# Twelve weight casts moved from ScalarE to GpSimd, and 52 more zero products on TensorE

**Profile.** One profiled execution on the slowest core, in us unless ns is written; L12 is line 12 of the kernel. 1 busy time (PEld: TensorE's weight loads), 2 busy tenths in 40 slices (PEclk: granted clock), 3 DMA queues, 4 the chain that ended last, 5 costly groups with the idle time before them and its releaser, 6 DMA issues.

```text
span 409.3 us, 11449 instructions; the slowest of 8 cores (405.6 to 409.3 us)
## 1 busy us (share of the span) xinstructions
PE 362.5 (89%) x4312; PEld 264.4 (65%) x4312; DVE 317.4 (78%) x758; ACT 294.4 (72%) x729; POOL 170.4 (42%) x116
## 2 busy tenths in 40 slices
PE   0999689999989899989998997998888988998997
PEld 0664366766768687668777885466666764665666
DVE  4779998999974668999688666999774558997952
ACT  1567499776997997986575583797793777966853
POOL 2499764797479589762000058200060260000000
PEclk9999899999998999999999998999996999999999
DMA  6984662442836646463000015620030000000000
GB/s 150 294 256 119 172 195 98 123 139 75 287 105 206 198 119 187 141 198 117 2 2 2 3 55 130 156 76 2 2 105 2 2 0 2 2 2 2 2 2 27
DMA packets 11781, 38.42 MB, mean 94 GB/s; under 512 B 1303, under 2 KB 2768, under 8 KB 11728
## 3 DMA queue, kind: packets, MB, share of 16 engines
q1 hardware_dynamic: 11728, 37.69, 30.8%
HBM read 37.42 MB, written 0.26 MB: 92 GB/s over the span
## 4 chain that ended last, share of the span: by engine, by line
PE 41%; DVE 23%; ACT 13%; POOL 9%; issue 6%; DMA 4%; SPq 2%; DVEq 0%; ACTq 0%; POOLq 0%
PE bank L584 9%; PE bank L586 7%; PE bank L585 7%; PE bank L664 5%; DVE turned L1158 5%; PE bank L817 5%; DVE neg_max L1350 5%; POOL ff_w L1545 4%; DMA staging<-in_w 4%; ACT probs L1065 4%; PE bank L786 2%; POOL self_w L1545 2%; PE bank L861 2%; ACT ff_w L933 1%; ACT L1115 1%
## 5 line engine op out<-in xcount | busy, mean ns | idle before, releaser
L1065 ACT ACTIVATE probs<-bank,neg_max 128x256 f32<-128x256 f32 (+1 forms) x256 | 83.3, 413 | 19.1 <-DVE neg_max L1350 18.3
L1567 POOL TENSOR_TENSOR rstd<-var_eps,minus_half 128x1 f32<-128x1 f32 x24 | 13.1, 549 | 150.6 <-DVE var_eps L1170 149.1
L1158 DVE TENSOR_TENSOR turned<-bank,turned 128x512 f16<-128x512 f32 (+1 forms) x96 | 63.8, 681 | 5.6 <-ACT turned L1076 5.1
L664 PE MATMUL bank<-zeros 128*128 128x512 f16 x218 | 62.6, 403 | 0.0
L1350 DVE TENSOR_REDUCE neg_max<-bank 128x2 f32<-128x512 f32 (+1 forms) x96 | 57.0, 612 | 5.7 <-PE bank L803 2.1
L817 PE MATMUL bank<-ident,probs 128*128 128x128 f32 (+1 forms) x384 | 56.3, 280 | 5.3 <-DVE ff_w L1256 3.5
L1076 ACT CAST turned<-bank 128x512 f16<-128x512 f32 (+1 forms) x96 | 54.5, 592 | 5.5 <-PE bank L817 5.0
L817 PEld LDWEIGHTS bank<-ident,probs 128*128 128x128 f32 (+1 forms) x384 | 42.5, 144 | 12.6 <-ACT probs L1065 5.4
L1545 POOL TENSOR_TENSOR cross_w<-staging,cross_w 128x1024 f16<-128x1024 f32 (+1 forms) x21 | 43.8, 2085 | 15.3 <-ACT cross_w L933 13.4
L1545 POOL TENSOR_TENSOR self_w<-staging,self_w 128x1024 f16<-128x1024 f32 x18 | 38.3, 2128 | 28.0 <-ACT self_w L933 27.6
L1545 POOL TENSOR_TENSOR ff_w<-staging,ff_w 128x1024 f16<-128x1024 f32 x18 | 38.3, 2130 | 15.6 <-ACT ff_w L933 14.4
(11 more groups left out here) (203 smaller groups left out, 1118.7 us busy)
## 6 DMA issues: line engine op xcount, KB each, us to landing
staging<-in_w SPq DMA_DIRECT2D x58, 512.0 KB, 5.7
staging<-in_mod_w SPq DMA_DIRECT2D x11, 512.0 KB, 4.3
x<-in_x SPq DMA_DIRECT2D x1, 256.0 KB, 2.7
staging<-in_w SPq DMA_DIRECT2D x1, 256.0 KB, 4.3
out_dram<-x SPq DMA_DIRECT2D x2, 128.0 KB, 1.7
cond<-in_cond SPq DMA_DIRECT2D x1, 128.0 KB, 5.6
cos_t<-in_cos_t SPq DMA_DIRECT2D x1, 128.0 KB, 6.9
sin_t<-in_sin_t SPq DMA_DIRECT2D x1, 128.0 KB, 7.8
```

The lines of the kernel that those rows point to most:

```text
L664: nc.tensor.matmul(banks[b][:], zeros[:, 0:P], zeros[:], start=True, stop=True)
L1065: last = nc.scalar.activation(probs[:, n % PROBS, r * w:(r + 1) * w], bank(name, k)[:, r * w:(r + 1) * w], ACT.Exp, bias=neg_max[:, n % 4, ...
L1158: return nc.vector.tensor_tensor(o, src, high, ALU.subtract)
```

**Timings so far.**

| what | value |
|---|---|
| median of 3 runs | 412.85 us (411.52 to 418.11) |
| profiled execution, its own time | 411.26 us |
| its span on the slowest core (core 4) | 409.3 us (405.6 to 409.3 over the cores) |
| TensorE matmul busy | 362.5 us (89%), 4312 matmuls, 218 rows of them zero products |
| VectorE busy | 317.4 us (78%) |
| ScalarE busy | 294.4 us (72%) |
| GpSimd busy | 170.4 us (42%), 116 instructions |
| chain that ended last | PE 41%, DVE 23%, ACT 13%, POOL 9%, issue 6%, DMA 4% |

**Computes.**

```python
x = _L0_xcond_ref(x, cond_1024, ctx_768, ...)           # 16 heads of 64, rotary positions
x = _L1_xcond_ref(x, cond_1024[:, None, :], ctx_768, ...) # 16 heads of 64, gated feed-forward
x = _L2_xcond_ref(x, cond_1024, ctx_768, ...)           # 16 heads of 16
x = _L3_xcond_ref(x, ctx_768, cond_1024, ...)           # 16 heads of 16
# layer 2, for one:
h1 = _modulate(_ln(x), sh_msa, sc_msa)
q, k, v = jnp.split(h1 @ W_qkv + b_qkv, 3, axis=-1)
x = x + (_attend(_heads(q), _heads(k), _heads(v)) @ W_proj + b_proj)
...
hidden = jax.nn.gelu(h3 @ W_fc1 + b_fc1, approximate=True)
x = x + (hidden @ W_fc2 + b_fc2)
```

**Modification.** ScalarE skips the casts of every chunk from number 55 on, and GpSimd makes them itself, straight ahead of its subtraction of the same chunk, after the same waits. Of the last fifteen chunks twelve are weights (the feed-forward of layer 2, and all of layer 3) and are affected; the other three are modulation chunks, which have no cast. The operation lists of ScalarE and GpSimd keep their order. In TensorE's list the order of the work is kept too, but the number of zero products goes from 210 to 262 in the list, in front of 18 operations: 13 more before `Ta204`, 9 more before `Hg0104` (the first transpose of stage g; `Z001` becomes `Z010`), 5 more before `Wh001`, 4 before `Rd201`, 3 each before `Wa203`, `kd102` and `Hj0001`, 2 before `Wb310`, and one each before ten others.

```diff
+POOL_CASTS = 55
...
-Of01 Of11 Of21 Of00 Of31 Of10 Of20 Of30 Z001 Hg0104 Z213 Hg0021 kg015 qg010 vg014 kg001 vg002 qg005 Z604 Sg0101
+uf112 Hf0010 uf014 gf015 gf000 uf001 gf102 uf105 Of01 Of11 Of21 Of00 Of31 Of10 Of20 Of30 Z010 Hg0104 Z213 Hg0021
...
             for name in ACT_ORDER:
                 if name[0] == "c":
+                    if int(name[1:]) >= POOL_CASTS:
+                        continue
                     wait_read(CHUNKS[int(name[1:])])
                     high_weights(CHUNKS[int(name[1:])])
                     continue
...
+            def wait_read(c):
+
+                if c[1] < 3:
+                    return
+                for name in readers_of(STAGES[c[1] - 3], c[2]):
+                    pool.wait_ge(product_made, made(name))
+                if c[1] == 5:
+                    pool.wait_ge(queries_turned, len(QUERIES_TURNED))
+                    wait_taken(pool, "z" + list(KEYS_TURNED)[-1][1:])
+
+            def high_weights(c):
+                pool.wait_ge(chunk_in[slot_of(c)], chunk_arrived(c))
+                nc.gpsimd.tensor_copy(chunk_out(c, HI), staged(c)).then_inc(weights_high, 1)
+
...
             for name in POOL_ORDER:
                 if name[0] == "c":
+                    if int(name[1:]) >= POOL_CASTS:
+                        wait_read(CHUNKS[int(name[1:])])
+                        high_weights(CHUNKS[int(name[1:])])
                     low_weights(CHUNKS[int(name[1:])])
                     continue
```

More of the change, by code:

```diff
@@ L100 @@
 PE_TEXT = """
[L101 to L115, removed]
@@ L126 @@
-Rk003 Tk210 Wk012 Z601 Wk114 Ok00 Tk315 Wk213 Z705 Wk312 Z701 Hl0041 Rk010 Z604 Ok01 fl005 fl103 Hl0120 Z610 Ol00
-fl011 Ol10 fl114 Ol20 Ol01 Ol30 Ol11 Ol21 Ol31
+Z606 qa000 Z601 ka001 ka012 xa003 ya004 qa105 ya010 ka101 xa102 ka113 qa015 Sa0041 ya100 ya112 qa113 va011 Sa2045
+xa113 Z602 va111 xa014 va000 Ta003 Ta102 Z613 Ta204 Z601 va100 Ta305 Sa4032 Wa004 Z603 Ra000 Ta404 Wa103 Sa0151 Oa00
+Ra100 Ta503 Sa6024 Oa10 Ta010 Ta115 Nb001 Z703 Wa203 Sa2115 Ra202 Ta603 Wa010 Ta704 Oa20 Ta212 Sa4110 Ta315 Z704
@@ new lines @@
+Ra014 Z703 Sa6102 Wa301 Kb103 Ta415 Ta514 Ra301 Oa01 Wa110 Ta614 Oa30 Ta712 Wa211 Ra110 Kb005 Ra211 Vb104 Wa312 Oa11
+Hb0050 zb103 Ra312 Z601 Oa21 zb001 Oa31 qb004 qb102 Vb000 Z601 xb005 Hb0131 Z601 xb104 Z606 Sb002 Sb105 Z603 qb010
+qb114 Sb301 Tb003 xb012 Tb105 Sb200 Tb304 xb111 Wb102 Wb005 Sb013 Tb201 Rb100 Sb112 Rb005 Z601 Wb304 Z601 Sb211
+Wb202 Rb304 Tb010 Tb113 Rb202 Ob00 Tb215 Sb314 Wb111 Ob10 Wb013 Wb210 Ob20 Rb015 Ob30 Rb112 Rb213 Tb314 Z703 Ob01
+Z002 Wb310 Z101 Hc0015 Z401 Ob11 Ob21 Rb314 fc003 Ob31 fc102 Ke100 Ke001 Ve005 Oc00 Hc0143 Oc10 Oc20 Ve102 Oc30
@@ new lines @@
+fc011 fc113 Z702 Hd0045 Oc01 Oc11 Oc21 Z203 kd102 Oc31 vd101 qd103 kd004 Hd0150 vd002 qd001 kd014 qd010 vd015 Sd0032
+Sd2014 kd110 Z602 qd115 Td003 vd111 Td100 Td205 Sd4023 Z601 Wd001 Td300 Sd6045 Rd001 Z601 Td402 Wd100 Td501 Od00
+Rd103 Sd0104 Td602 Td705 Z702 Wd201 Od10 Sd4135 Z701 Td014 Td110 Z704 Rd201 Wd302 Z703 Ch005 Sd2121 Rd300 Td413
+Td514 Od20 Od30 Sd6105 Wd014 Td212 Td311 Z701 Wd213 Vh005 Rd014 Td610 Td713 Rd212 Wd111 Od01 Wd314 Rd110 Kh003
+He0012 Rd314 Od11 Od21 Od31 Z601 qe100 qe004 He0112 Se200 Z602 Se004 Z601 qe011 Te202 Te000 qe114 Se011 Se112 We000
@@ new lines @@
+Z601 Se314 Te011 Se210 Re002 Z604 We011 Te112 Se104 Re011 Oe00 We200 Te312 We111 Te214 Te100 Re111 Oe01 Se302 We214
+We100 We311 Oe11 Re214 Re312 Te301 Re100 Oe21 Re204 Oe31 We302 Oe10 Oe20 Z102 Re301 Hf0104 Z504 Oe30 Z701 gf115
+uf112 Hf0010 uf014 gf015 gf000 uf001 gf102 uf105 Of01 Of11 Of21 Of00 Of31 Of10 Of20 Of30 Z010 Hg0104 Z213 Hg0021
+kg015 qg010 vg014 kg001 vg002 qg005 Z604 Sg0101 Sg4124 Z613 Tg013 Tg115 Sg2110 Tg412 Z601 Tg513 Z601 Sg6145 Wg010
+Tg212 Tg311 Sg2003 Wg214 Tg611 Tg715 Sg0040 Wg112 Tg201 Tg303 Wg315 Tg004 Sg6025 Rg013 Wg101 Tg100 Sg4042 Og01 Tg601
@@ new lines @@
+Tg703 Wg005 Tg404 Z601 Tg500 Z601 Hh0152 Z605 Wg201 Wg304 qh010 Rg003 Z602 Sh0125 Sh2114 Og00 Z701 Th010 Z705 Th113
+Th212 Hh0015 Th314 Z702 Wh113 Wh212 Wh314 qh001 Wh015 Z703 Rh010 Z701 Sh2042 Sh0035 Z704 Oh01 Th201 Th300 Kk004
+Th002 Vk003 Wh201 Wh300 Th105 Z606 Wh001 Hi0120 Wh105 Z604 Rh003 fi015 Oh00 fi111 Z705 Hi0002 Oi01 Oi11 Oi21 fi003
+Oi31 fi105 Z602 Oi00 Hj0110 Oi10 Z202 Oi20 Oi30 kj012 vj013 qj015 Z707 Hj0001 Z709 kj002 qj005 vj003 Z604 Sj2101
+Sj4025 Z610 Tj214 Tj313 Sj0001 Z603 Tj404 Tj505 Z601 Sj4123 Wj110 Tj004 Tj101 Sj2002 Wj205 Tj411 Tj513 Sj6052 Wj004
@@ L128 @@
+Tj201 Tj300 Z601 Sj6145 Wj213 Tj601 Tj702 Sj0135 Wj100 Tj612 Tj714 Wj301 Tj013 Rj000 Tj111 Z604 Oj00 Wj015 Wj312
+Z704 Rj013 Hk0001 Z704 Oj01 qk004 Z605 Sk2052 Sk0030 Hk0114 Z604 Tk205 Z603 qk011 Wk204 Tk305 Tk002 Z601 Sk0143
+Wk301 Z601 Tk105 Wk000 Sk2121 Tk014 Z601 Wk100 Tk115 Rk003 Tk210 Wk012 Z601 Wk114 Ok00 Tk315 Wk213 Z705 Wk312 Z701
+Hl0041 Rk010 Z604 Ok01 fl005 fl103 Hl0120 Z610 Ol00 fl011 Ol10 fl114 Ol20 Ol01 Ol30 Ol11 Ol21 Ol31
 """
```

**Predicted.** Where the casts move, GpSimd's list was taken to bound the kernel. A saving of 2.6 us at stage g and a 0.6 us charge for other zeros summed to -2.0 us: 410.6 us predicted, range 406.5 to 414.0.

**Outcome.** Run time went up by 0.56%.

| what | before | after |
|---|---|---|
| median | 412.53 us (410.57 to 418.11, 9 runs) | 413.67 us (412.44 to 415.76, 9 runs) |
| profiled execution, its own time | 411.26 us | 413.15 us |
| its span | 409.3 us (core 4) | 411.4 us (core 0), 409.7 us on core 4 |

The ratio after to before is 1.0056 with a 95% interval of 1.0034 to 1.0079: the change costs about 2.3 us (0.0056 x 412.5), and the interval lies wholly above 1. In some executions of any of these kernels the cores of a die run at a lower granted clock throughout and take longer; the medians count them, the ratios leave them out.

The account below looks back on a forecast made before the run.

Parts of the forecast that it names:

- together about 2.6 us: Stage g: reciprocal about 0.9 us earlier, plus 1.7 us saved on the thirteen zeros behind it at the faster rate.
- The cast's price: One cast on GpSimd, which had no row of its own: between 0.9 and 2.1 us, taken as 1.1.
- The strongest way to a slower kernel: Cast costs 2.1 us; reciprocals 2.1 (g) and 2.0 us (j) late, 2 us of zeros: about 417 us; no own chance given.
- The reciprocals: Stage g's opening reciprocal comes about 0.9 us earlier; stage j's, at 332.5 us, hardly moves.
- The clock's gain at the entry of stage g: Thirteen zeros behind stage g's reciprocal took 4.49 us; at the faster rate they take 2.8, saving 1.7.
- The other zeros: The other 43 zeros, 9.3 us at 216 ns each, should mostly fill waits; charged 0.6 us by judgement.

**Why the prediction was wrong.**

The prediction was 410.6 us, a gain of 2 us by its sum (412.85 less 2.0 would be 410.9); the change cost about 2.3 us (ratio 1.0056, interval 1.0034 to 1.0079). The measured 413.67 us still lies in the range given, 406.5 to 414.0, but only because the range reached past the time before the change: the mechanism forecast, a gain, did not come out.

**The main cause.** GpSimd's moved work met VectorE's key placement. In stage g (self-attention of layer 2) the two pairs of placements took 1.54 and 2.68 us instead of 0.61 and 0.62, 3.0 us more in all, because GpSimd was multiplying, casting or subtracting in SBUF under them. TensorE waited for the keys (busy 0.20 us of 3), and came out of the wait with the clock at 1.2 GHz instead of 2.4 for some 3 us (some 7 on two of the eight cores). Together the stage grew by about 4 us (3.1 to 5.7 on the single cores), and the same in small cost 1.3 us in stage j (self-attention of layer 3). With the same casts and zeros, but GpSimd made to wait until the keys were placed, both losses were gone and the kernel took 408.45 us; with only one of the twelve casts moved, a pair took 3.34 us and stage g grew by 4.3 us.

**The step that failed.** The prediction said that at stage g the earlier reciprocal and the zeros' clock save "together about 2.6 us", and went on to stage j. It asked of GpSimd only when its results would be ready, and whether the list would be through in time for the next reciprocal. It charged nothing for what runs beside the list; the runs show 3.0 us of held VectorE work there, and about 4 us of stage time. Before the change, GpSimd's subtraction of chunk 62 (the first weights of layer 3) waited for ScalarE's cast of it (256.95 to 258.00 us) and started at 258.08 us, 0.4 us after the last placement. With its own cast, GpSimd starts as soon as the last product has read the old weights, 254.41 us, which is just when VectorE places the keys. The first pair was caught for another reason: the reciprocal and with it the keys came earlier (the first pair by 2.6 us), but GpSimd's multiplication ahead of chunk 62 only by 0.6 us (252.30 to 251.69), as the cast of chunk 58 now stands in front of it.

**How the two engines hold each other.** A placement alone takes 0.34 to 0.36 us. On all eight cores, in all six kernels, every one that took longer ended 0.14 to 0.15 us after the end of a GpSimd instruction, be it a multiplication, a cast or a subtraction, while a pair of VectorE's instructions that read PSUM kept its 0.60 us under the same cast. The other order occurs too: before the change, on core 1, a subtraction of GpSimd that began under one of VectorE with two inputs from SBUF (18.65 us, in the first stage) took 2.65 us instead of 2.13. The Trainium skill's page "SBUF — State Buffer", section "Who interferes with whom", states that VectorE and GpSimd share a pair of SBUF ports as an exclusive lock, that a `tensor_scalar` can run in a mode that takes it, and that whoever issues first keeps it for the whole instruction while the other "fully blocks". The traces agree with this by the 0.14 to 0.15 us above. That it is the port and not another shared part was not tried apart.

**The cast's price** was right: 1.04 us, estimated 1.1. The strongest way to a slower kernel named in the prediction, a cast of 2.1 us, did not happen; the kernel became slower by another way. The Trainium skill's page "GPSIMD Engine Reference", section "Engine selection", has GpSimd near line rate with one input, and about twice as slow as VectorE with two. The trace agrees roughly: the cast of a chunk took 1.04 us (1.05 on ScalarE), and the subtraction of one 2.13 us against 1.22 on VectorE, which makes two of them at the start of the kernel.

**The reciprocals** named in the prediction were right: the one of stage g was forecast 0.9 us earlier and came 1.0 us earlier, counted from the last one of stage f (17.14 to 16.14 us); the one of stage j was to stay and came 0.3 us earlier, counted from the one ahead of it.

**The clock's gain at the entry of stage g** was over-sized. The thirteen zeros do run in 2.97 us instead of 4.66 on core 4, but the 1.7 us were not all to be had. Before the change only four of the eight cores fell to the lower clock there, and their interval from the second reciprocal of stage g to the first of stage h was 32.9 us against 32.1 on the other four. With the zeros alone all eight took 32.1 to 32.2. So the lower clock had cost about 0.9 us on half of the cores, and nothing on the rest.

**The other zeros** were charged 0.6 us. No run shows such a charge: the kernel with the zeros alone reached stage f 0.7 us earlier, but one without any added zero (a single cast moved) 0.5 us earlier as well, so such differences come without them; and its whole time, ratio 0.9959 (0.9882 to 1.0037), can't be told from no change.

**A third reciprocal was overlooked.** The prediction named two reciprocals that a weight subtraction held up. The one that opens stage i (feed-forward of layer 2) was another. GpSimd's rows on core 4, first before the change and then after it:

```profile
297.08 2.13 POOL L1545 TENSOR_TENSOR self_w<-staging,self_w 128x1024 f16<-128x1024 f32 x1 [4.84 <-ACT self_w L933]
...
304.01 0.55 POOL L1567 TENSOR_TENSOR rstd<-var_eps,minus_half 128x1 f32<-128x1 f32 x1 [0.18 <-POOL cross_w L1545]
```
```profile
293.56 1.04 POOL L1565 CAST self_w<-staging 128x1024 f16<-128x1024 f32 x1
...
304.67 0.55 POOL L1584 TENSOR_TENSOR rstd<-var_eps,minus_half 128x1 f32<-128x1 f32 x1 [0.82 <-DVE var_eps L1173]
```

Before, the first of three subtractions waited for ScalarE's cast, and the reciprocal stood behind all three; now GpSimd casts from 293.56 us on, and the reciprocal waits for VectorE alone. The interval from the second reciprocal of stage h to this one fell from 12.32 to 11.61 us in every kernel that moved all the casts, and not with the zeros alone (12.33): 0.7 us of gain that the sum lacked.

**What to carry to other kernels.**

Work handed to GpSimd is not free because its list has gaps: lay its new instructions on the time axis beside VectorE's, and look for those that read and write only SBUF, above all where another engine waits for them. A trace of before can show the price already: here one placement took 0.51 us instead of 0.35 and ended 0.15 us after a GpSimd subtraction. When an engine that the diff does not touch becomes busier with the same number of instructions (here VectorE by 4.7 us at 758, on the same core), compare the durations of its lines first. Making GpSimd wait for the instruction that it would hold up cost less than it saved, and turned a loss of 0.6% into a gain of 0.9% (ratio 0.9914, interval 0.9835 to 0.9993).

**What the runs showed of the hardware that was not expected.**

A VectorE instruction that needs 0.35 us, from float16 to float16 in SBUF, was stretched to 2.28 us, and its record shows this as busy time, not as idle time before it: no view of waits names GpSimd for it. The hold was there under a GpSimd multiplication, cast and subtraction alike. And it is the short TensorE wait behind it that makes it dear. With the twelve casts moved and no zero added, the same held work cost 2.7 us between the second reciprocal of stage g and the first of stage h on the two cores whose clock stayed at 2.4 GHz, 3.9 us where it was at 1.2 GHz for some 3 us, and 5.3 to 5.6 us where it was there for some 7 us.
